# Layer 1's key projection two units later, its split and the row of maxima one unit later, in a gated cross-attention kernel

## What was changed

In layer 1 the two key projections of sequence j+2 come after the scores of units 8 and 9 and no longer of 6 and 7, the copy between the two GpSimd subtractions comes at unit 11 and not 10, and the transposed row of maxima of sequence j+1 comes at unit 21 and not 20. Layer 0 keeps its places. No instruction is added, removed or resized; SyncE's order of DMAs stays as it was.

```diff
             placed, taken = 0, layer + 1
+            keys_at, parts_at, row_at = ((6, 7), 10, 20) if layer == 0 else ((8, 9), 11, 21)
             for j in range(B):
                 for u in range(2 * NCH):
...
-                    if j + 2 < B and u in (6, 7):
-                        use("keys", j + 2, u - 6, "act")
-                    if j + 2 < B and u == 10:
+                    if j + 2 < B and u in keys_at:
+                        use("keys", j + 2, u - keys_at[0], "act")
+                    if j + 2 < B and u == parts_at:
                         use("parts", j + 2, 0, None)
-                    if j + 1 < B and u == 20:
+                    if j + 1 < B and u == row_at:
                         use("row", j + 1, 0, "dve")
```

## The computation

```python
qkv = x @ Wqkv + bqkv                      # x: (8, 100, 128), layer-normed
qkv_a = xa @ Wqkv_aux + bqkv_aux           # xa: the context, (8, 1444, 128)
dots = jnp.einsum('bhqd,bhkd->bhqk', q, k) * scale
dots_aux = jnp.einsum('bhqd,bhkd->bhqk', q, ka) * scale
p = jax.nn.softmax(dots, axis=-1)
pa = jax.nn.softmax(dots_aux, axis=-1)
h_main = jnp.einsum('bhqk,bhkd->bhqd', p, v)
h_aux = jnp.einsum('bhqk,bhkd->bhqd', pa, va)
gate = jax.nn.sigmoid(g).reshape(1, H, 1, 1)
out = h_main * (1.0 - gate) + h_aux * gate
```

## Baseline

| what | value |
|---|---|
| time, median of three runs | 2740.88 us |
| the profiled execution's own time | 2735.5 us |
| its span | 2733.7 us |
| TensorE matmul busy | 2210.8 us (81%) |
| VectorE busy | 1594.8 us (58%) |
| ScalarE busy | 1213.2 us (44%) |
| GpSimd busy | 556.7 us (20%) |
| layer 1, 713 to 769 us: TensorE, VectorE, ScalarE busy in 56 us | 48.90, 38.13, 29.65 us |
| granted TensorE clock there | 1.00 |

### Its profile

How to read it: one execution, slowest core, us unless ns; L and a number is a source line. 1 busy time by engine, 2 the same in 40 slices (tenths; PEclk the granted TensorE clock), 3 DMA queues, 4 the chain that set the end, 5 groups by cost and what they waited for, 6 DMA issues and landing times.

```text
span 2733.7 us, 46668 instructions
## 1 busy us (share of the span) xinstructions
PE 2210.8 (81%) x18459; PEld 1374.4 (50%) x18459; DVE 1594.8 (58%) x2353; ACT 1213.2 (44%) x2309; POOL 556.7 (20%) x203
## 2 busy tenths in 40 slices
PE   4899999558898875589889998989898999455488
PEld 2566667326566653345455544545454545244366
DVE  5666663545666745475757667584747576643321
ACT  1355555114554551364647364555646474111132
POOL 1101100010110001233425242432334242000000
PEclk6799999758999985689899898999898999666689
DMA  5544540063444301000000000000000000022200
GB/s 79 80 73 75 64 63 13 1 80 52 63 66 64 54 4 57 11 1 13 0 11 3 1 13 1 12 1 12 1 13 0 13 1 1 22 90 71 64 1 7
DMA packets 101695, 85.47 MB, mean 31 GB/s; under 512 B 43245, under 2 KB 96786, under 8 KB 101082
## 3 DMA queue, kind: packets, MB, share of 16 engines
q1 hardware_dynamic: 100602, 82.13, 17.6%
q10 hardware_dynamic: 864, 0.15, 0.1%
HBM read 42.52 MB, written 0.41 MB: 16 GB/s over the span
## 4 chain that ended last, share of the span: by engine, by line
PE 61%; DVE 16%; ACT 8%; issue 6%; DMA 5%; POOL 3%; SPq 1%; DVEq 0%; ACTq 0%; POOLq 0%
PE psum L561 57%; DMA ctxT<-in_ctxT 4%; DVE arena L1563 3%; ACT arena L1259 2%; DVE n L1826 2%; POOL rk L1411 2%; DVE M L1899 1%; DMA M<-arena 1%; ACT arena L1142 1%; PE psum L903 1%; POOL stat L1361 1%; ACT arena L1107 1%; ACT arena L1111 1%; ACT Psum L1244 1%; DVE arena L1884 1%
## 5 line engine op out<-in xcount | busy, mean ns | idle before, releaser
L1142 ACT ACTIVATE arena<-psum 121x800 f32<-121x800 f32 (+2 forms) x400 | 335.3, 840 | 327.6 <-PE psum L561 323.8
L1411 POOL TENSOR_TENSOR rk<-n,exponents 121x16 f32<-121x16 f32 (+2 forms) x113 | 327.9, 2902 | 531.8 <-DVEq L1828 530.7
L561 PE MATMUL psum<-arena,ctxk 121*128 121x400 f32 (+3 forms) x1024 | 346.2, 486 | 29.3 <-ACT arena L1274 25.0
L1259 ACT ACTIVATE arena<-psum,rk 121x100 f32<-121x100 f32 (+2 forms) x1248 | 312.1, 371 | 70.3 <-POOL rk L1411 48.7
L1558 DVE CUSTOM_DVE_ANT_0 arena<-psum,arena 100x722 bf16<-100x722 f32 x256 | 225.3, 908 | 143.1 <-PE psum L561 138.8
L561 PE MATMUL psum<-qeff,xkT 128*121 128x400 f32 (+2 forms) x832 | 301.3, 503 | 7.9 <-DVEq L1889 5.4
L1563 DVE TENSOR_REDUCE arena<-psum 100x1 f32<-100x722 f32 x256 | 222.6, 905 | 145.4 <-PE psum L561 144.9
L561 PE MATMUL psum<-arena 121*9 121x100 f32 (+3 forms) x6928 | 282.1, 255 | 7.5 <-ACT arena L1331 4.8
L561 PEld LDWEIGHTS psum<-arena,ctxk 121*128 121x128 f32 (+2 forms) x1024 | 182.4, 200 | 157.5 <-issue 65.5
L561 PE MATMUL psum<-late,xkT 128*121 128x512 f32 (+2 forms) x452 | 233.7, 646 | 22.5 <-issue 20.5
L561 PEld LDWEIGHTS psum<-qeff,xkT 128*121 128x121 f32 (+2 forms) x832 | 148.3, 182 | 166.5 <-issue 112.8
(11 more groups left out here) (410 smaller groups left out, 2963.3 us busy)
## 6 DMA issues: line engine op xcount, KB each, us to landing
ctxT<-in_ctxT SPq DMA_DIRECT2D x25, 722.0 KB, 4.9
arena<-arena SPq DMA_DIRECT2D x48, 181.5 KB, 6.0
late<-arena SPq DMA_DIRECT2D x48, 181.5 KB, 6.2
arena<-arena SPq DMA_DIRECT2D x48, 179.5 KB, 7.2
late<-arena SPq DMA_DIRECT2D x48, 179.5 KB, 7.2
ctxT<-in_ctx SPq DMA_DIRECT2D x9, 665.5 KB
ctxk<-in_ctx SPq DMA_DIRECT2D x8, 665.5 KB
arena<-in_e_W SPq DMA_DIRECT2D x2, 2048.0 KB, 10.1
```

Of the source, the lines that this page charges most:

```text
L561: return pe.matmul(o, l, r, start=start, stop=stop, skip_group_check=True, **k)
L1142: act.activation(P3[0:r, d % PROBS, :].rearrange("p (a k) -> p a k", a=2), slot(s, r, GROUP), ACT.Exp).then_inc(ring.emptied["act"], 1)
L1259: i = act.activation(S_all[0:r, c, h * T:(h + 1) * T], bank(2 * s + k // 4, r, GROUP)[:, (k % 4) * T:(k % 4 + 1) * T], ACT.Copy, scale=rk[ ...
L1411: pool.tensor_tensor(rk[0:r, at, :], n2[0:r, at, :], exponents[0:r, 0, :], ALU.pow).then_inc(sem("a2_norms_inverted"), 1)
```

## Forecast, written ahead of the run

The prediction took TensorE to set the pace in layer 1, idling once per sequence for the context. Its terms, 18 + 4.5 - 7 - 2 - 1 = 12.5 us less, gave 2728 us, between 2718 and 2739 us.

## On the chip

Run time stayed within half a per cent, up by 0.39%.

The changed kernel takes 2750.47 us against 2741.12 us for the kernel before (medians of six runs each); the ratio is 1.0039, with a 95% interval of 1.0026 to 1.0051. By the ratio it is slower by some 11 us (the medians differ by 9.4 us), where 12.5 us less was forecast. The profiled execution after took 2748.18 us over a span of 2746.3 us; TensorE is busy 2221.8 us in it, 11.0 us more than before for the same number of matmuls, and its other time hardly changed (2746.3 - 2221.8 = 524.5 us against 2733.7 - 2210.8 = 522.9 us).

A forecast was written before the change was run, and what follows sets the result against it.

The forecast's parts named there:

- The context's waits go: Layer 1, key projection of sequence j+2: its idle wait of about 3 us for the context goes, 6 x 3 = 18 us.
- The row's waits go: Layer 1, row of maxima: its wait for VectorE, usually 0.76 us, goes, 6 x 0.75 = 4.5 us less.
- The first stack of keys brings a new wait: Layer 1, TensorE comes 3.8 us sooner, the split hardly earlier: new wait about 1.2 us, 7 us in six sequences.
- the 3 us of slack: Kernel before, layer 1: first stack complete near 768.3 us, first maximum needing it at 771.31 us, 3 us of slack.
- The late row costs: Layer 1, shift placed close to first score unit: 0.4 us more each, 2 us in all, 1 us in last sequence.
- The rival that was named: Stack lands 3 us, shift 2 us after TensorE asks: about 2748 us; chance 0.06 for slower by over 0.2%.

The follow-up runs named there:

- the fastest version: Kernel before with the context loaded ahead of the own keys' shift, row at unit 21 and 72 extra matmuls at layer 1's start: 2697.96 us, ratio 0.9850.

## Afterwards

### Why the prediction was wrong

The main cause: the later projection turned one wait into another of the same size, and the lower clock that followed the new wait lasted longer. Six waits for the context (about 18 us) became six waits for the stacked keys (17.1 us), that is for the six DMAs that lay out the split keys for the score matmuls, so the later projection won next to nothing. In layer 1, over 625 to 985 us, TensorE then ran 58.0 us at its lower clock (granted 0.50, 1.2 GHz) where it had run 17.6 us, and that made the loss: over the whole program its matmuls took 11.0 us more for the same number of them, and its other time grew by 1.6 us.

- *The context's waits go, 18 us.* Right: they fell from 20.0 to 2.4 us in the layer.
- *The row's waits go, 4.5 us.* Right in the trace (7.5 to 2.2 us), but worth nothing alone: with only the row moved the kernel took 2737.67 us, ratio 1.0001.
- *The first stack of keys brings a new wait of 1.2 us per sequence, 7 us.* The mechanism was right and the size was not: 2.6 to 3.1 us each, 17.1 us. TensorE asked for the stack when forecast, 30.4 us after the loop opened with the DMAs of the own keys' shift. The step that failed is the landing: I added the issue of six DMAs (4.2 us) and the median landing (6.0 us), 10.2 us (behind 758.36 us that is 768.6 us, and not 768.3 us as written). The last of the six is issued 3.2 us behind the first and takes 8.54 us to land, and first issue to use takes 11.7 to 12.2 us; all six, 1.1 MB, go through full DMA engines at 116 to 128 GB/s. So the 3 us of slack that I read in the kernel before were about 1 us (12.95 us from first issue to use there, less 11.7 to 12.2 us), and its trace hinted at it: its DMA engines stayed full until about 770 us, where the sum had the stack landed near 768 us. With the maxima asked for one unit later in the changed kernel, the waits on the stack were gone and it took 2723.07 us.
- *The late row costs 2 us at the first score unit and 1 us in the last sequence.* No wait for it showed in the six sequences; the last one cost 1.0 us as forecast.
- *Nothing on TensorE's clock.* This term was missing. The forecast counted a microsecond of wait as a microsecond. With the six waits filled by throw-away matmuls the changed kernel took 2717.72 us, with as many, smaller ones placed where TensorE idled anyway 2730.72 us; by their ratios to the kernel before that is 11.5 us (give or take 5 us), though the stack came no sooner. The Trainium skill, on the page TensorE: Matmul & The Clock Gate, section HAM oscillation — how this bites in real kernels, says that matmul bursts cut by DMA waits fall to half rate again and again, and that the cost is half the time spent so. The trace agrees for these two kernels: 45.6 us at the lower clock without the filling less 23.8 us with it is 21.8 us, half of it 10.9 us. It does not for the change against the kernel before: half of 58.0 - 17.6 us is 20.2 us, nearly twice the 11.0 us by which the matmuls grew, and this difference is not explained.

Put together: the waits that the forecast named fell by 4.8 us (17.6 for the context and 5.3 for the row, less 17.1 for the stack and 1.0 for the last sequence), where 12.5 us was forecast. Other, shorter waits took that back: over the whole program TensorE's time outside matmuls grew by 1.6 us. With the 11.0 us of slower matmuls the profiled execution is 12.6 us longer; over all runs the measured loss is 0.0039 x 2741 = 10.7 us.

The rival that was named, both chains longer than read, gave 2748 us and was right in its first half (the stack) and wrong in its second (the shift). That its time lies so near the measured one is luck, since it had no term for the clock either. What remains open is why the clock stayed low for 13 us behind three of the stack waits and for 0 to 5 us behind context waits of the same length; this was not tried.

The idle time was real, but its cause lay one step earlier than the projection. SyncE issued the context behind the placing of the own keys' shift, which waits for the row of own maxima that the list puts at unit 4. With the context loaded ahead of that and the projection left at units 6 and 7, the kernel took 2716.05 us, ratio 0.9915; the same load order with the projection at 8 and 9 took 2750.62 us, ratio 1.0056.

### What to carry to other kernels

Where a wait sits inside a loop of dependent steps, moving the waiting step later spends the slack of the next step in the loop; the gain is real only if the released step comes earlier, so issue the load sooner. Slack behind a group of DMAs is counted to the landing of the last one, which here came 11.7 to 12.2 us behind the first issue, and not from the median of one; the rows of DMA share show how long the engines stay full. A wait of TensorE costs its length and what the clock does after it, so compare kernels by the granted clock behind each wait as well as by the waits.

### What the runs showed of the hardware that was not expected

At each turn of layer 2's loop TensorE sat idle about 3 us that the profile books as issue (20.9 us in 7 turns between 1100 and 2250 us; 20.5 us in the kernel before, so it is no part of the change's loss). With 72 more matmuls ahead of the loop, in both places that were tried, this idle time was gone: layer 2 took 1198.0 and 1198.6 us where it took 1217.0 us, and the fastest version fell from ratio 0.9912 to 0.9850 (2710.22 to 2697.96 us). Its cause was not tested beyond that; it is a reminder that a few instructions more or less ahead of a loop can move the time by more than the change under study.
